# Issuing all shift copies of a relative-attention kernel from one queue, and placing value products between raw relative scores

### What does this kernel compute?

```python
xn = _layernorm(x)
AC = jnp.einsum('bhid,bhjd->bhij', q + u_bias[None, :, None, :], k)
BD = jnp.einsum('bhid,hjd->bhij', q + v_bias[None, :, None, :], rp)
BD = _rel_shift(BD)
attn = jax.nn.softmax((AC + BD) * scale, axis=-1)
out = jnp.einsum('bhij,bhjd->bhid', attn, v)
...
x = x + s * g        # layer 0, then layer 1 on the new x
```

### What was edited?

SP issues all eight shift copies of every pair: pairs 0 and 1 alone, from pair 2 on two pairs in one set of eight. ScalarE issues none. The values of batch 0 are made between the raw scores of pairs 2 and 3, those of batch 1 between pairs 3 and 4; ScalarE evacuates them in the same order. In phase 13 the value product of group 5 stands ahead of layer 1's first transpose.

```diff
--- before.py
+++ after.py
@@ -51,8 +51,7 @@
 
 PHASES = BLOCKS // 2
 AHEAD = 5
-SINGLES = AHEAD - 1
-BY_SP = 5
+SINGLES = 2
 RAW_RING, BD_RING, S_RING, P_RING = 12, 12, 4, 8
 RINGS = BD_RING // 2
 WARM_UP = 19
@@ -288,12 +287,12 @@
         def raw_room(u):
             return raw_sb[:, u % RAW_RING, :]
 
-        def shift_rows(queue, k, pairs, r):
+        def shift_rows(sp, k, pairs, r):
 
             at, to, skip = 2 * k % RAW_RING, 2 * k % BD_RING, SPAN - 1 - r
             run = (2 * pairs - 1) * RAW_W + L
             source, target = (a[r::SPAN, i:i + 2 * pairs, :].rearrange("p u n -> p (u n)") for a, i in ((raw_sb, at), (bd, to)))
-            queue.dma_start(target[:, 0:run], source[:, skip:skip + run]).then_inc(window_in[k % RINGS], 16)
+            sp.dma_start(target[:, 0:run], source[:, skip:skip + run]).then_inc(window_in[k % RINGS], 16)
 
         @block.sync
         def _(sp):
@@ -309,13 +308,13 @@
             load_x(2)
             load_x(3)
 
-            def shift_pairs(k, pairs, rows):
+            def shift_pairs(k, pairs):
 
                 sp.wait_ge(S["raw_out"], 2 * (k + pairs))
                 sp.wait_ge(S["ends_out"], k + pairs)
                 if 2 * (k + pairs) > BD_RING:
                     sp.wait_ge(S["summed"], 2 * (k + pairs) - BD_RING)
-                for r in range(rows):
+                for r in range(SPAN):
                     shift_rows(sp, k, pairs, r)
 
             def load_weights(part):
@@ -324,11 +323,13 @@
 
             sp.dma_start(wi[:, :], w_int).then_inc(in_int, 16)
             for k in range(SINGLES):
-                shift_pairs(k, 1, BY_SP)
+                shift_pairs(k, 1)
+            for k in range(SINGLES, AHEAD - 1, 2):
+                shift_pairs(k, 2)
             sp.dma_start(biases[:, :], pack_c).then_inc(in_bias, 16)
             for k in range(PHASES):
                 if k % 2 == 0 and k + AHEAD < PHASES:
-                    shift_pairs(k + AHEAD - 1, 2, SPAN)
+                    shift_pairs(k + AHEAD - 1, 2)
                 if STEP_WEIGHTS <= k < STEP_WEIGHTS + B_PARTS:
                     load_weights(k - STEP_WEIGHTS)
             for t in range(TILES):
@@ -525,12 +526,6 @@
             def raw_pair_out(k):
                 raw_out(2 * k)
                 raw_out(2 * k + 1)
-                if k < SINGLES:
-
-                    act.wait_ge(S["raw_out"], 2 * (k + 1))
-                    act.wait_ge(S["ends_out"], k + 1)
-                    for r in range(BY_SP, SPAN):
-                        shift_rows(act, k, 1, r)
 
             def exponentials(u):
                 t, slot, half, quad = place(u)
@@ -619,14 +614,14 @@
             act.activation(table_try[:, :], eps_col[:, :], ACT.Exp)
             raw_pair_out(1)
             k_out(0, 0)
-            for k in range(2, AHEAD):
-                raw_pair_out(k)
+            raw_pair_out(2)
+            v_out(0)
+            raw_pair_out(3)
+            v_out(1)
+            raw_pair_out(4)
             for k in range(PHASES + 1):
                 if k + AHEAD < PHASES:
                     raw_pair_out(k + AHEAD)
-                if k == 0:
-                    v_out(0)
-                    v_out(1)
                 if k == STEP_K[0][2]:
                     k_out(0, 1)
                 if k in STEP_GATE:
@@ -1240,16 +1235,21 @@
             pe.wait_ge(S["rp_out"], 2)
             make_qu(0)
             make_k(0, 0)
-            for k in range(2, AHEAD):
-                raw_phase(k)
+            raw_phase(2)
+
+            pe.wait_ge(S["qu_out"], PAIR)
+            make_v(0)
+            raw_phase(3)
+
+            pe.wait_ge(S["k_out"], 1)
+            make_v(1)
+            raw_phase(4)
             for k in range(PHASES + 1):
                 if k < PHASES:
                     scores_and_raws(k)
                 if k == 0:
-                    make_v(0)
                     pe.wait_ge(S["ends_out"], AHEAD + 1)
                     make_qu(1)
-                    make_v(1)
                 if k == STEP_K[0][2]:
                     pe.wait_ge(S["v_out"], 1)
                     make_k(0, 1)
@@ -1282,10 +1282,6 @@
                         pe.wait_ge(S["ends_out"], k + AHEAD + 1)
                     turn_scores(2 * k - 2)
                     turn_scores(2 * k - 1)
-                if k == STEP_TURN1:
-
-                    pe.wait_ge(S["raw_out"], BLOCKS)
-                    turn1(0)
                 if k == STEP_X[0][1]:
                     pe.wait_ge(S["hidden_done"], 1)
                     turn_x(2)
@@ -1304,6 +1300,10 @@
                     project_bias(QKVR1, slice(0, QKVR))
                 if k in VALUES_LAST:
                     values(STEP_VALUES.index(k))
+                if k == STEP_TURN1:
+
+                    pe.wait_ge(S["raw_out"], BLOCKS)
+                    turn1(0)
                 if k == STEP_DOWN:
                     pe.wait_ge(S["k_out"], 2 * SLOTS)
                     down()
```

### What does the profiler show before the change?

One profiled execution on the slowest core, in us unless ns is written; L12 is line 12 of the kernel. 1 busy time (PEld: TensorE's weight loads), 2 busy tenths in 40 slices (PEclk: granted clock), 3 DMA queues, 4 the chain that ended last, 5 costly groups with the idle time before them and its releaser, 6 DMA issues.

```text
span 118.8 us, 3735 instructions; the slowest of 8 cores (117.7 to 118.8 us)
## 1 busy us (share of the span) xinstructions
PE 102.6 (86%) x1481; PEld 61.1 (51%) x1481; DVE 58.7 (49%) x218; ACT 57.4 (48%) x132; POOL 47.5 (40%) x80
## 2 busy tenths in 40 slices
PE   6999889426999998998999999999959989989860
PEld 2344333202574566855456785386445647566640
DVE  0055883040464174453637262546734275819963
ACT  4012335533335687693667684542433746543730
POOL 8223891028073994412404440444331342075200
PEclk9999999955579999999999999999999999986999
DMA  2899222444137238766785862580000000000001
GB/s 42 205 300 281 83 102 88 171 135 178 48 86 218 59 92 220 190 161 191 236 215 124 264 181 50 134 223 8 0 0 0 6 0 0 0 3 6 0 0 44
DMA packets 6564, 12.90 MB, mean 109 GB/s; under 512 B 1553, under 2 KB 4241, under 8 KB 5778
## 3 DMA queue, kind: packets, MB, share of 16 engines
q1 hardware_dynamic: 5874, 11.42, 33.9%
q10 hardware_dynamic: 672, 1.24, 3.3%
HBM read 4.04 MB, written 0.13 MB: 35 GB/s over the span
## 4 chain that ended last, share of the span: by engine, by line
PE 57%; DVE 13%; ACT 9%; DMA 7%; ACTq 5%; issue 5%; POOL 1%; SPq 1%; DVEq 0%
PE ps L1149 11%; PE ps L1091 10%; DMA x<-x_all 7%; PE ps L1163 7%; PE ps L1127 5%; ACTq L296 5%; PE ps L1050 5%; PE ps L1100 4%; ACT raw_sb L523 4%; PE ps L1056 4%; PE ps L1200 2%; ACT gated L606 2%; PE ps L1212 2%; DVE stats L701 1%; DVE xn L969 1%
## 5 line engine op out<-in xcount | busy, mean ns | idle before, releaser
L430 POOL TENSOR_SCALAR s_sb<-s_sb,s_max 128x512 f32<-128x512 f32 x32 | 21.9, 694 | 39.5 <-DVE s_max L792 39.5
L792 DVE CUSTOM_DVE_ANT_0 s_sb<-ps,bd 128x512 f32<-128x512 f32 x32 | 20.8, 689 | 10.9 <-PE ps L1127 10.9
L1091 PE MATMUL ps<-rp,qv 32*32 32x512 f32 x256 | 19.3, 659 | 5.7 <-ACT raw_sb L523 5.2
L523 ACT ACTIVATE raw_sb<-ps 128x512 f32<-128x512 f32 x32 | 17.3, 593 | 10.6 <-PE ps L1091 7.9
L542 ACT ACTIVATE prob<-ps 128x512 f32<-128x512 f32 x32 | 17.4, 595 | 9.3 <-PE ps L1149 9.1
L1149 PE MATMUL ps<-wa,s_sb 128*128 128x128 f32 x128 | 17.4, 277 | 1.6 <-DVE raw_sb L742 0.9
L742 DVE COPY raw_sb<-ps 128x16 f32<-128x16 f32 x16 | 2.8, 174 | 31.6 <-PE ps L1100 31.6
L1127 PE MATMUL ps<-keys,qu 32*32 32x512 f32 x256 | 18.3, 628 | 0.0
L1149 PEld LDWEIGHTS ps<-wa,s_sb 128*128 128x128 f32 x128 | 14.0, 141 | 6.0 <-issue 2.9
L1100 PEld LDWEIGHTS ps<-rp,qv 32*32 32x32 f32 x256 | 7.0, 112 | 10.5 <-issue 7.0
L1163 PE MATMUL ps<-prob,v_ext 128*32 128x128 f32 x256 | 8.5, 275 | 1.0 <-ACT prob L542 0.7
(11 more groups left out here) (147 smaller groups left out, 142.6 us busy)
## 6 DMA issues: line engine op xcount, KB each, us to landing
bd<-raw_sb SPq DMA_DIRECT2D x48, 129.5 KB, 2.8
bd<-raw_sb SPq DMA_DIRECT2D x20, 64.5 KB, 1.9
wb<-pack_b SPq DMA_DIRECT2D x4, 263.5 KB, 3.8
x<-x_all SPq DMA_DIRECT2D x4, 256.0 KB, 8.7
bd<-raw_sb ACTq DMA_DIRECT2D x12, 64.5 KB, 2.0
wi<-w_int SPq DMA_DIRECT2D x1, 576.0 KB, 8.4
wave<-waves ACTq DMA_DIRECT2D x1, 288.0 KB, 5.4
wa<-pack_a SPq DMA_DIRECT2D x1, 276.0 KB, 6.8
```

Source lines behind the costliest of these rows:

```text
L430: pool.tensor_scalar(s_sb[:, u % S_RING, :], s_sb[:, u % S_RING, :], -1.0, s_max[:, u % (2 * S_RING):u % (2 * S_RING) + 1], ALU.mult, ALU. ...
L523: act.activation(raw_room(u)[:, 0:L], B(RAW[u % 2]), ACT.Copy).then_inc(S["raw_out"], 1)
L792: dve.tensor_tensor_reduce(s_sb[:, u % S_RING, :], B(SCORE[u % 2]), bd_room(u), -1.0, BIG, ALU.add, ALU.min, s_max[:, u % (2 * S_RING):u % ...
L1091: ins = pe.matmul(B(RAW[u % 2])[rows_of(strip), :], qv[at, slot, columns_of(t, half, strip)], rp[at, slot, w:w + L], start=True, stop=True)
```

### How long did it take before?

| what | value |
|---|---|
| time, median of 3 runs | 120.7 us (120.64 to 121.94) |
| profiled execution | 120.67 us; span of its slowest core 118.8 us |
| busy share | TensorE 86%, VectorE 49%, ScalarE 48%, GpSimd 40% |
| ScalarE's copy of one raw block (L523) | 593 ns; a pair at 22.03 us took 1.08 us |
| second value product of phase 0 (L1056, at 34.77 us) | 1.16 us |
| raw products to the start of their copy, at 35.86 us | 1.13 us |
| shift copies to landing | doubles 2.8 us, singles 1.9 to 2.0 us (median) |
| chain that ended last | TensorE 57%, VectorE 13%, ScalarE 9%, DMA 7%, ScalarE's queue 5% |

### What happened to the run time?

The edit saved 4.6% of the run time.

The changed kernel takes 115.19 us (median of four executions, 114.91 to 115.52; a fifth on record took 116.19) against 120.9 us before; the ratio is 0.954, 95% interval 0.946 to 0.962.

A forecast was written before the change was run, and what follows sets the result against it. ScalarE was taken to set the pace between 15 and 37 us, with TensorE the chain behind 37 us. From 120.7 us, 5 for the stretch and 0.4 for the late transpose were subtracted, giving 115.3 us, range 114.0 to 118.0.

The forecast's parts named there:

- ScalarE sets the pace, because it issues three copies between its copies of two pairs: Between 15 and 37 us: ScalarE copies a pair in 1.08 us, then issues three shift copies (2.28 us) before the next.
- A raw pair costs 1.13 us to the copy plus 1.08 for it: Raw scores after the change: 1.13 us from products to copy, plus 1.08 us for the copy, per pair.
- the starts that the prediction counted: Raw products: pair 2 at 20.31 us, then pairs 3 to 6 at 22.7, 25.1, 27.4 and about 29.8.
- The values fill the gaps, so the clock should stay up: Raw-score stretch: value products fill TensorE's gaps, and nearly unbroken work should hold up the clock, 0.75 in 18 to 30 us.
- the clock should stay up: Raw-score stretch: with TensorE nearly unbroken, its granted clock, a mean 0.75 in 18 to 30 us before, should not fall.
- the forecast of 5 us for this stretch: Raw scores of pair 2 onward: some 5 of 6 us gained, after about 1 us is given back at pair 6.
- The rival called likelier: Same stretch: the clock still falls and only 2 to 3 us of gain remain; no chance of its own given.
- were to give back about 1 us: Pair 6's end products wait for the second query evacuation, which gives back about 1 us of the gain.
- SP keeps up: SP's queue: 16 singles from 15.27 end at 25.6 us, eight doubles at 31.3, landed by 34; pair 2 summed at about 36.
- The rival, a queue that lands its copies 8 us late: Single queue's doubles land some 8 us late, sums of pairs 2 to 5 stall TensorE: 122.5 us; slower got 0.04.
- The late swap was forecast at 0.4 us: Late, at layer 1's first transpose: the value product ahead needs an evacuation ending 0.5 us earlier, gaining 0.4 us more.

### Why was the prediction right in its total, and where its steps missed?

The kernel went from 120.9 to 115.19 us; 115.3 was forecast. The main cause lies in the stretch from the raw scores of pair 2 to the first transposes of scores, and it has two halves. ScalarE no longer issues three shift copies (1.8 to 2.3 us) between its copies of two pairs, and the value products that now stand in TensorE's pauses keep its clock up (over 18 to 30 us on core 3 the granted clock is 1.00 instead of 0.68). The two are worth more together than apart: with the shift copies moved to SP alone the kernel took 118.94 us (1.9 us faster), with the values moved alone 121.02 us (no gain), with both 116.47 us (4.3 us faster). The late swap of value product and transpose, alone, gave a ratio of 0.995, 0.6 us. 4.3 + 0.6 = 4.9 us of the measured 5.6 to 5.7. The two ratios, 0.964 and 0.995, multiply to 0.959, within the interval of the whole change (0.946 to 0.962), so the remaining 0.7 to 0.8 us is not resolved.

- "ScalarE sets the pace, because it issues three copies between its copies of two pairs": true of the pitch. Without the issues the products of the next pair followed after 2.26 and 2.47 us, until the clock fell, where 3.1 to 3.7 had passed on core 3. But the pace bought only 1.9 us by itself, because TensorE still had pauses with no work in them and its clock still fell: on core 3 it averaged 0.76 over 18 to 30 us (0.68 before), and the products of pair 4 took 1.95 us instead of 1.09.
- "A raw pair costs 1.13 us to the copy plus 1.08 for it": that is 2.21, yet the starts that the prediction counted lie 2.3 to 2.4 us apart. Measured were 2.26 to 2.46 (core 3, whole change); the two terms are right, but leave out the 0.05 to 0.26 us from the end of the copy to the next products. The counted starts held, for no reason that the prediction gave.
- "The values fill the gaps, so the clock should stay up": the mechanism is right. With the copies moved and eight idle products put where the values would stand, the kernel took 116.38 us, 2.6 us less than with the copies alone and the same as with the values there. The values earn their place chiefly by keeping TensorE going; that they left phase 0, where they were made before, is worth 1.2 us on a core that keeps its clock (the stretch is 13.10 us instead of 14.29), and next to nothing in the time.
- The step that failed is "the clock should stay up" as a statement on all cores. In the profiled execution the granted clock was 1.00 on cores 0 to 3 and 6; on cores 4, 5 and 7 it was 0.83 to 0.91 over 18 to 30 us. That was not the only such execution: in each of the five on record two to four cores have a mean clock of 0.947 or 0.948 over the whole span, as cores 5 and 7 have here, and in four of the five one of them is the slowest. Core 3, which keeps its clock, did the stretch in 13.10 us instead of 18.78, a gain of 5.7; core 7, which set the time, in 15.34 instead of 19.05, a gain of 3.7. So the forecast of 5 us for this stretch was too low for the one kind of core and too high for the time, where both moves together measured 4.3. The rival called likelier, that the clock still falls and only 2 to 3 us remain, came true on some cores in its first half; on cores 5 and 7, 3.4 and 3.7 us remained.
- The pieces of those 5 us on core 3, which keeps its clock: pair 6 was to start 9.5 us after pair 2 and did so after 9.45 (28.70 - 19.25). The end products of pair 6, which wait for the second query evacuation (it ended at 30.14 us, they began at 30.20), were to give back about 1 us; pair 6 to the transposes went from 3.21 to 3.65 us, so 0.44.
- "SP keeps up": yes. Its first 24 copies were reckoned to take 16.0 us and took 15.42 (14.55 to 29.97). With the profile's median of 2.8 us to landing, pair 2 was there at about 32.8; its sum began at 35.19. By the trace of core 3 the sums wait for TensorE's products only (10.3 us in five waits), and no wait for a copy shows. The rival, a queue that lands its copies 8 us late, did not come about.
- The late swap was forecast at 0.4 us and is worth 0.6. On core 3 the value products began 2.57 us behind the transposes of scores and now begin 1.87 behind them, at 80.24 us, as ScalarE's exponentials and VectorE's evacuation both end at 80.1 and layer 1's transpose no longer stands ahead; that transpose then finds its tile ready (0.33 us, no wait).

So the mechanism was largely right, but that the total came within some 0.1 us is partly luck. The stretch was sized 0.7 us too high for the time (5 against 4.3) and the swap 0.2 too low (0.4 against 0.6), and the measured parts add up to less than the whole (4.9 against 5.6 to 5.7). Between the slowest cores of the two profiled executions (spans of 118.8 us on core 5 before, 113.1 us on core 7 now) 1.5 of the 5.7 us lie ahead of the stretch: core 5 began it at 20.31 us, core 7 at 18.77. The products of pair 1, ahead of what the change acts on, were already that far apart (16.94 and 15.40 us). The stretch itself gave 3.4 us there, and what lies behind it 0.7.

That copies issued from one engine instead of two land no later fits the Trainium skill, "Trainium Kernel Development and Optimization", Key Constraints: queues of several engines share the same 16 DMA engines, and issuing from several saves only issue time. The traces agree: singles landed after 1.9 to 2.0 us and doubles after 2.8 before, 1.9 and 2.8 after. What counts is whose issue time it is: ScalarE's queue had 5% of the chain that ended last before and has 0% now, and SP's queue, which had 1%, no longer appears in it.

### What carries over to other kernels?

A DMA issue on an engine that also frees a bank can be part of the pitch of whatever waits for that bank (here three issues took 1.8 to 2.3 us of each of the first four pairs); move it to an engine that has nothing else to do, if that one has the time for all of them. When a faster pitch leaves TensorE with pauses, look at the granted clock before counting the gain: work put in the pauses, even idle products, can be worth more than the pitch itself (here 2.6 us on top of 1.9). And price two parts of such a change together as well as alone, and on the core that sets the time, not on the best one.

### What was not expected of the hardware?

- The clock fell with short pauses. With the copies alone TensorE's longest pauses on core 3 ahead of the slow products were 1.14 and 1.34 us, and the products of pair 4 ran at 1.95 instead of 1.09 us, which is the lower of the clock's two levels (1.2 instead of 2.4 GHz). With the values moved alone, core 1 stayed at that level through 30 to 37 us, and the window there shows a granted clock of 0.50.
- Eight cores with the same program part ways: in one execution with both moves five cores held the clock at 1.00 through 18 to 37 us, while cores 0, 1 and 4 fell to 0.83 to 0.90 in 18 to 30 us and 0.69 to 0.80 in 30 to 37. It cost them 2.2 us of the stretch (15.34 to 15.36 us instead of 13.10 to 13.14), and the time is that of the slowest. What decides which cores fall stays open.
